# Decoder layer on one core: additions of the norms moved off GpSimd, decay terms spread once per half group, the high half of two chunks as a product

## The edit

GpSimd keeps only the power of each norm. The addition of eps goes to VectorE, right behind the aggregation of the variances, and for the rms norm to ScalarE, behind the sums of squares. The decay terms are laid out so that the high and low parts of half a group stand side by side, and one spread of 128x2048 takes the place of two of 128x1024. The high half of chunks 2 and 3 of the hidden values was the maximum of the float32 values with themselves, rounded to float16 on the way out; it is now their product with a bfloat16 one.

```diff
-        adt_hi = sb("adt_hi", [P, 2 * HEADS, L], F32R)
-        adt_lo = sb("adt_lo", [P, 2 * HEADS, L], F32R)
+        adt = sb("adt", [P, 2 * 2 * HEADS, L], F32R)
...
-                for n, dst in ((1, adt_hi), (2, adt_lo)):
-                    col = dta_g[p][:, n, 2 * HEADS * h:2 * HEADS * (h + 1)]
-                    pool.affine_select(out=dst[:, :, :], in_=col.unsqueeze(2).to_broadcast([P, 2 * HEADS, L]),
-                                       compare_op=ALU.is_ge, fill=0.0, base=0,
-                                       pattern=[[0, 2 * HEADS], [1, L]], channel_multiplier=-1
-                                       ).then_inc(sem("adt"), 1)
-
-            def inv_sqrt(n, src, name_in, count, name_out, done_count):
+                cols = dta_g[p][:, GT * HEADS * (1 + h):GT * HEADS * (2 + h)]
+                pool.affine_select(out=adt[:, :, :], in_=cols.unsqueeze(2).to_broadcast([P, GT * HEADS, L]),
+                                   compare_op=ALU.is_ge, fill=0.0, base=0,
+                                   pattern=[[0, GT * HEADS], [1, L]], channel_multiplier=-1
+                                   ).then_inc(sem("adt"), 1)
+
+            def inv_sqrt(n, name_in, count, name_out):
 
                 wait(pool, name_in, count)
-                pool.tensor_tensor(var_e[n][:, :], src, eps4[:, :], ALU.add).then_inc(sem(name_out + "_e"), 1)
-                wait(pool, name_out + "_e", done_count)
                 pool.tensor_tensor(rstd[n][:, :], var_e[n][:, :], minus_half[:, :], ALU.pow).then_inc(sem(name_out), 1)
...
             def norm_y(g, p):
-                inv_sqrt(2, ss[:, :], "sumsq", GT * (g + 1), "rms", g + 1)
+                inv_sqrt(2, "sumsq_e", g + 1, "rms")
...
# ScalarE, behind the four sums of squares
+                wait(act, "sumsq", GT * (g + 1))
+                act.activation(var_e[2][:, :], ss[:, :], ACT.Identity, bias=eps4[:, 0:1]).then_inc(sem("sumsq_e"), 1)
...
# VectorE, first and second norm
                 wait(dve, f"stats{n}", GT * (g + 1))
-                wait(dve, f"rstd{n}_e", g)
+                wait(dve, f"rstd{n}", g)
                 wait(dve, f"shift{n}", g)
                 dve.sem_inc(sem("gate"), 1)
                 for t in range(GT):
                     ins = v.bn_aggr(mv[n][:, t, :], stats[n][:, t, :])
                 ins.then_inc(sem(f"mv{n}"), 1)
+                wait(dve, f"mv{n}", g + 1)
+                v.tensor_tensor(var_e[n][:, :], mv[n][:, :, 1], eps4[:, :], ALU.add).then_inc(sem(f"var{n}"), 1)
...
# VectorE, expert step
-                v.tensor_tensor(h[:, 2:4, 0, :], wide[:, 2:4, :], wide[:, 2:4, :], ALU.max
-                                ).then_inc(sem("hid_high2"), 1)
+                v.tensor_tensor(h[:, 2:4, 0, :], wide[:, 2:4, :],
+                                ones16[:, 0:1].unsqueeze(2).to_broadcast([P, NF - 2, STEP]), ALU.mult).then_inc(sem("hid_high2"), 1)
...
# VectorE, last norm
                 ins.then_inc(sem("mv2"), 1)
+                dve.wait_ge(sem("mv2"), f + 1)
+                v.tensor_tensor(var_e[f % TOTALS][:, :], mv[f % TOTALS][:, :, 1], eps4[:, :], ALU.add
+                                ).then_inc(sem("var2"), 1)
...
# TensorE
-                    wait(pe, "adt", 4 * g + 2 * (t // 2) + 2)
+                    wait(pe, "adt", 2 * g + t // 2 + 1)
...
-                    mm(segs[t % 2][:, :], after[:, :], adt_hi[:, hs, :], start=True, stop=False)
-                    mm(segs[t % 2][:, :], after[:, :], adt_lo[:, hs, :], start=False, stop=True
+                    mm(segs[t % 2][:, :], after[:, :], adt[:, hs, :], start=True, stop=False)
+                    mm(segs[t % 2][:, :], after[:, :], adt[:, 2 * HEADS + hs.start:2 * HEADS + hs.stop, :], start=False, stop=True
                        ).then_inc(sem("seg"), 1)
```

More of the change, by code:

```diff
@@ L155, in decoder_layer @@
         alog = sb("alog", [P, HEADS])
-        a_exp = sb("a_exp", [P, HEADS])
+        a_exp = sb("a_exp", [P, GT * HEADS])
         wq_s = sb("wq_s", [P, D])
@@ L268, in decoder_layer @@
         x2_back = [w[:, :, :].bitcast(F32).rearrange("p j (h c) -> p (j h) c", c=GT * D) for w in (conv_hi, conv_lo)]
-        dta = sb("dta", [P, 3, SEQS * HEADS])
-        dta_g = [sb(f"dta_g{p}", [P, 3, GT * HEADS]) for p in range(2)]
+        dta = sb("dta", [P, GROUPS, 3 * GT * HEADS])
+        dta_dt = dta[:, :, 0:GT * HEADS]
+        dta_hi, dta_lo = (dta[:, :, GT * HEADS:3 * GT * HEADS].rearrange(
+            "p g (h n c) -> p g h n c", n=2, c=2 * HEADS)[:, :, :, n, :] for n in range(2))
+        dta_g = [sb(f"dta_g{p}", [P, 3 * GT * HEADS]) for p in range(2)]
         xT_g = [sb(f"xT_g{p}", [P, GT, L]) for p in range(2)]
@@ L693, in norm_y @@
             def norm_y(g, p):
-                inv_sqrt(2, ss[:, :], "sumsq", GT * (g + 1), "rms", g + 1)
+                inv_sqrt(2, "sumsq_e", g + 1, "rms")
             def norm_a(g, p):
                 wait(pool, "x1", g)
-                inv_sqrt(0, mv[0][:, :, 1], "mv0", g + 1, "rstd0", g + 1)
+                inv_sqrt(0, "var0", g + 1, "rstd0")
             def norm_b(b, p):
                 wait(pool, "x2", b)
-                inv_sqrt(1, mv[1][:, :, 1], "mv1", b + 1, "rstd1", b + 1)
+                inv_sqrt(1, "var1", b + 1, "rstd1")
             def send_rows(c_, p, t):
@@ L739, in _ @@
             for f in range(GROUPS):
-                inv_sqrt(f % TOTALS, mv[f % TOTALS][:, :, 1], "mv2", f + 1, "rstd2", f + 1)
+                inv_sqrt(f % TOTALS, "var2", f + 1, "rstd2")
         @block.scalar
@@ L761, in _ @@
             act.activation(dtw[:, 2, :], dtw[:, 1, :], ACT.Exp).then_inc(sem("dt_act"), 1)
-            act.activation(a_exp[:, :], alog[:, :], ACT.Exp).then_inc(sem("dt_act"), 1)
+            act.activation(a_exp[:, :].rearrange("p (s h) -> p s h", h=HEADS),
+                           alog[:, :].unsqueeze(1).to_broadcast([P, GT, HEADS]), ACT.Exp).then_inc(sem("dt_act"), 1)
             act.wait_ge(sem("dt_done"), 3)
@@ L1034, in _ @@
             dve.wait_ge(sem("dt_done"), 10)
-            v.scalar_tensor_tensor(dta[:, 0, :], dtw[:, 0, :], 0.0, dtw[:, 7, :], ALU.max, ALU.add
+            by_group = lambda n: dtw[:, n, :].rearrange("p (g k) -> p g k", g=GROUPS)
+            by_half = lambda n: dtw[:, n, :].rearrange("p (g h c) -> p g h c", g=GROUPS, h=2)
+            v.scalar_tensor_tensor(dta_dt, by_group(0), 0.0, by_group(7), ALU.max, ALU.add
                                    ).then_inc(sem("dt_done"), 1)
@@ L1038, in _ @@
             dve.wait_ge(sem("dt_act"), 2)
-            v.scalar_tensor_tensor(dt3[:, 1, :, :], dta[:, 0, :].rearrange("p (s h) -> p s h", h=HEADS), -1.0,
-                                   a_exp[:, :].unsqueeze(1).to_broadcast([P, SEQS, HEADS]), ALU.mult, ALU.mult
+            v.scalar_tensor_tensor(by_group(1), dta_dt, -1.0,
+                                   a_exp[:, :].unsqueeze(1).to_broadcast([P, GROUPS, GT * HEADS]), ALU.mult, ALU.mult
                                    ).then_inc(sem("dt_done"), 1)
             dve.wait_ge(sem("dt_done"), 12)
-            v.tensor_copy(dta[:, 1, :].bitcast(F32R), dtw[:, 1, :]).then_inc(sem("dt_done"), 1)
+            v.tensor_copy(dta_hi.bitcast(F32R), by_half(1)).then_inc(sem("dt_done"), 1)
             dve.wait_ge(sem("dt_done"), 13)
-            v.tensor_tensor(dta[:, 2, :].bitcast(F32R), dtw[:, 1, :], dta[:, 1, :], ALU.subtract
+            v.tensor_tensor(dta_lo.bitcast(F32R), by_half(1), dta_hi, ALU.subtract
                             ).then_inc(sem("dt_done"), 1)
@@ L1062, in group_dt @@
             def group_dt(g, p):
-                wait(dve, "adt", 4 * (g - 1))
-                v.tensor_copy(dta_g[p][:, :, :], dta[:, :, bass.ds(GT * HEADS * g, GT * HEADS)]
+                wait(dve, "adt", 2 * (g - 1))
+                v.tensor_copy(dta_g[p][:, :], dta[:, bass.ds(g, 1), :].rearrange("p g k -> p (g k)")
                               ).then_inc(sem("dta_g"), 1)
@@ L1111, in times_dt @@
                     wait(dve, "x_turned", 2 * g + h + 1)
-                    dtc = dta_g[p][:, 0, 2 * HEADS * h:2 * HEADS * (h + 1)]
+                    dtc = dta_g[p][:, 2 * HEADS * h:2 * HEADS * (h + 1)]
                     v.tensor_tensor(xdt[:, 2 * h:2 * h + 2, :].rearrange("p t (h n) -> p (t h) n", n=HD),
```

## The computation

```python
x = layernorm(x + mixer(x))        # conv, silu, decay, state recurrence, gate, rms norm, projection
x = layernorm(x + attention(x, ctx_1024))
x = layernorm(x + experts(x))      # 16 experts, the best 4 of each token, gelu between two products
def _layernorm(x, axis=-1, eps=1e-05):
    m = jnp.mean(x, axis=axis, keepdims=True)
    v = jnp.var(x, axis=axis, keepdims=True)
    return (x - m) / jnp.sqrt(v + eps)
# in the mixer
decay = jnp.exp(A[None, :] * dt_t)
y = y * jax.lax.rsqrt(jnp.mean(y * y, axis=-1, keepdims=True) + EPS) * norm_w
```

## Where the time went without the edit

| | |
|---|---|
| time, median of 3 runs | 587.21 us (586.98 to 588.17) |
| the profiled execution's own time, its span | 586.31 us, 584.6 us |
| TensorE busy | 487.9 us (83%) |
| VectorE busy | 443.9 us (76%) |
| ScalarE busy | 369.1 us (63%) |
| GpSimd busy | 386.8 us (66%) |

### Its profile

One profiled execution on the slowest core, in us unless ns is written; L12 is line 12 of the kernel. 1 busy time (PEld: TensorE's weight loads), 2 busy tenths in 40 slices (PEclk: granted clock), 3 DMA queues, 4 the chain that ended last, 5 costly groups with the idle time before them and its releaser, 6 DMA issues. The chain is left out here.

```text
span 584.6 us, 15221 instructions
## 1 busy us (share of the span) xinstructions
PE 487.9 (83%) x4476; PEld 420.1 (72%) x4476; DVE 443.9 (76%) x1140; ACT 369.1 (63%) x859; POOL 386.8 (66%) x406
## 2 busy tenths in 40 slices
PE   3678898989999798988478998999999989893491
PEld 3657786878778686877457887889998989792230
DVE  1668889898989899797747999878787767582174
ACT  0445768587767668666559866778787777581035
POOL 6013524688878688887658777777777777777152
PEclk9999999989999899989769899999999999897696
DMA  7030303151413223231348354466655676682793
GB/s 281 21 102 4 116 19 119 38 160 43 135 63 107 89 88 121 68 98 47 105 80 126 77 139 96 141 101 160 165 146 106 151 162 144 138 177 104 289 337 93
DMA packets 97895, 69.55 MB, mean 119 GB/s; under 512 B 71770, under 2 KB 82658, under 8 KB 96673
## 3 DMA queue, kind: packets, MB, share of 16 engines
q1 hardware_dynamic: 83538, 47.02, 30.4%
q0 software_dynamic: 8768, 17.07, 11.3%
q10 hardware_dynamic: 5520, 4.59, 2.5%
HBM read 28.49 MB, written 23.35 MB: 89 GB/s over the span
## 5 line engine op out<-in xcount | busy, mean ns | idle before, releaser
L726 POOL DMA_INDIRECT parts_dram<-arena x144 | 155.8, 1082 | 43.9 <-issue 38.7
L713 POOL DMA_INDIRECT rows_dram<-rows,pos x128 | 134.0, 1047 | 46.1 <-issue 35.9
L923 ACT ACTIVATE arena<-bank,b_s 128x256 f32<-128x256 f32 (+1 forms) x320 | 123.9, 445 | 46.2 <-PE bank L1498 32.1
L1748 PE MATMUL bank<-w_all,arena 128*128 x512 | 99.8, 221 | 7.1 <-DVE arena L1413 4.2
L1749 PE MATMUL bank<-w_all,arena 128*128 x512 | 99.0, 221 | 0.0
L1750 PE MATMUL bank<-w_all,arena 128*128 x512 | 98.5, 220 | 0.0
L1422 DVE TENSOR_TENSOR arena<-bank,arena 128x256 f32<-128x256 f32 x72 | 30.5, 423 | 43.6 <-PE bank L1750 38.8
L1748 PEld LDWEIGHTS bank<-w_all,arena 128*128 128x128 f16 x512 | 50.2, 98 | 10.6 <-issue 9.0
L1749 PEld LDWEIGHTS bank<-w_all,arena 128*128 128x128 f16 x512 | 50.2, 98 | 2.5 <-issue 0.2
L674 POOL TENSOR_SCALAR_AFFINE_SELECT adt_hi<-dta_g 128x1024 fp32r<-128x1024 f32 x16 | 21.6, 1349 | 43.7 <-DVE dta_g L1065 32.6
L1750 PEld LDWEIGHTS bank<-w_all,arena 128*128 128x128 f16 x512 | 50.4, 98 | 0.0
(11 more groups left out here) (282 smaller groups left out, 1504.0 us busy)
## 6 DMA issues: line engine op xcount, KB each, us to landing
rows<-w_all SPq DMA_DIRECT2D x16, 512.0 KB
arena<-parts_dram SPq DMA_DIRECT2D x8, 1024.0 KB, 7.1
w_stage<-in_w1T_dram SPq DMA_DIRECT2D x16, 256.0 KB, 3.9
w_stage<-in_w2T_dram SPq DMA_DIRECT2D x16, 256.0 KB, 2.6
parts_dram<-arena POOLq DMA_INDIRECT x144
arena<-in_xT_dram SPq DMA_DIRECT2D x4, 512.0 KB, 6.5
xT_g<-in_xT_dram SPq DMA_DIRECT2D x8, 256.0 KB, 3.2
arena<-in_x_dram SPq DMA_DIRECT2D x8, 256.0 KB, 2.9
```

Of the source, the lines that this page charges most:

```text
L713: pool.indirect_dma_start(rows_dram, bass.IndirectOffsetOnAxis(ap=pos[p][:, n:n + 1], axis=0), rows[p][:, t, k, :], None).then_inc(sem(f"r ...
L726: pool.indirect_dma_start(parts_dram, bass.IndirectOffsetOnAxis(ap=dst, axis=0), y_s[j % Y_RING][:, h, :], None, bounds_check=limit, oob_i ...
L923: ins = act.activation(hid[p][:, f, n * width:(n + 1) * width], banks[2 * p + f // 2][:, at:at + width], ACT.Gelu, bias=b1_s[:, bass.ds(e, ...
L1748: mm(ps, hd[:, f, 1, rows_of_h], w2[:, f, 0, :], start=(f == 0), stop=False)
```

## A guess before measuring

VectorE's fixed order and the products between its steps bound the loop, GpSimd having slack. Loop +3, last stage +0.5 and the chain before the experts -1 gave +2.5 us: 589.5 us, range 585.0 to 593.5.

## On the chip

Change in run time: +3.1%.

The change made the kernel slower: 604.85 us (median of 4, 603.21 to 608.14) against 587.1 us (584.75 to 588.17), a ratio of 1.0311 with a 95% interval of 1.0277 to 1.0346. That is 17.75 us. The profiled execution took 605.55 us, its span is 603.8 us.

The account below looks back on a forecast made before the run.

Parts of the forecast that it names:

- The sign: Whole kernel: slower by 2.5 us, with a chance of 0.53 for slower, 0.25 for faster, 0.22 for within 0.2%.
- the danger: Loop: VectorE operations with two SBUF inputs stand until GpSimd's spread ends; a joined one of 2.1 us holds them longer.
- the term for the holds: Loop: the joined spread holds VectorE about 1 us longer in perhaps half the groups; 0.3 us a group after the 60%.
- slack that does no harm: Loop: GpSimd, busy 23.98 of a 32 us period, has slack; losing three additions a group brings little back.
- 60% of the additions and holds: Loop: this share of both reaches the period, 0.3 + 0.3 us over 8 groups, 5 us at most, 3 likely.
- The price of the additions: Loop: two additions on VectorE, each some 0.16 us plus a drain of about 0.1, cost 0.5 us a group.
- The product: High half of the hidden values: nothing expected from this edit; it takes 685 ns, like the subtractions beside it.
- the last stage: Last stage: VectorE's sum stretches the power; the period of 3.28 us stays or grows by up to 0.2, 0 to 1 us.
- The gain of 1 us ahead of the experts: Last group's chain before the experts: shorter paths gain about 1 us.

## Review

### Why the prediction was wrong

The main cause: VectorE was held by GpSimd's spreads of the decay terms, 10 to 12 us more than before. Between the copies of groups 1 and 7 the loop grew from 188.8 to 204.8 us, and the time in which VectorE's operations stood beyond their usual length from 11.6 to 23.8 (21.9, counted by single instructions). The joined spread alone, with all additions left where they were, took 601.24 us (ratio 1.0207), with as much held time as the whole change (23.6 us). Exchanging two parts of GpSimd's order, so that the first spread falls beside operations that it doesn't hold, took the changed kernel from 604.85 us to 590.77 us (ratio 1.0031 to the kernel before), with no work removed. That exchange removed 16.5 us of held time, more than the change had added.

- **The sign and the cause were named, the size was not.** The prediction was +2.5 us, 589.5 us, range 585.0 to 593.5, and it called the spread the danger. The time was 604.85 us.
- **The step that failed: the term for the holds, 0.3 us a group.** It took a joined spread to hold VectorE 1 us longer in perhaps half the groups, at the first spread alone. Before, a first spread held the shift about 0.9 us in most groups. After the change it held the weight subtractions about 1.8 us or more in seven of eight groups. The second spread had no term at all, and it held the carry addition in five groups (in two before). In the five periods that have all parts, copy to first tap grew by 0.87 us and the carry addition by 0.63 us on average: 1.5 us a period.
- **GpSimd's shorter path was taken for slack that does no harm.** The loop had no term for it. With the additions gone from GpSimd, a first spread starts up to 0.4 us earlier against VectorE's order in some groups and meets the second of two weight subtractions, where it had met the shift behind them. With the additions moved and two spreads as before, the kernel took 600.61 us; the joined spread with the additions left in place took 601.24 us. Alone they cost 13.5 and 14.2 us and together 17.75, since both fill the same stretch: about 3.2 us from copy to first tap in most groups with either alone or both, against about 2.3. In two of the five full groups of the kernel after the spread starts no earlier than before (1.07 us after the copy against 0.97) and the subtraction is held even so, 2.91 us for 0.69; why stays open.
- **That 60% of the additions and holds reach the period was wrong too.** The added holds (12.2 us, or 10.3 by single instructions) and the additions (six periods of 0.47 us, 2.8) make 13 to 15 of the 16.0 us by which the loop grew. Part of the rest is a wait of VectorE: over five periods the v product came 0.65 us later after the routing logits, of which 0.54 came back at a later wait for TensorE. In five of six groups of the kernel after (the last one, at the lower clock in every run, left out), TensorE's granted clock was at the lower of its two levels (1.2 instead of 2.4 GHz) in the products ahead of it, and the v product came 3.45 or 3.47 us after the logits; before, it came after 2.05 to 3.47 us.
- **The price of the additions was right, as far as it can be read.** I gave 0.5 us a group; the parts with the first and the second norm grew by 0.20 and 0.27 us. With the additions moved, two spreads, and the rms norm's power ahead of the first spread, the kernel took 588.27 us, ratio 0.9986: there 8.1 us less held time than before made up for the additions and whatever else they brought.
- **The product and the last stage came as forecast.** The product takes 684 ns, the maximum took 685 (the subtractions beside it took 686 and 684, not 685 and 686 as I wrote). The Trainium skill (VectorE: DVE Perf Modes, in the section on the TRN2 errata) gives (N+151)/0.96 ns for a float32 `tensor_tensor` addition, 691 ns for 512 elements, and the trace agrees within 1%. The last stage's period went from 3.28 to 3.24 us, with the power stretched from 1.01 to 1.39 us by the sum beside it.
- **The gain of 1 us ahead of the experts is not shown.** From the last copy to the first expert product it took 63.3 us before and 62.4 after, but 66.4 with the joined spread alone and 64.4 with the additions moved and two spreads. Behind the last expert step 2.5 us were lost that had no term.

The mechanism stood in the trace ahead of the change: a shift of 0.16 us took 1.08, a carry addition 2.01, each ending with a spread. The Trainium skill (SBUF — State Buffer, "SBUF: two separate sides") describes the port pair that VectorE and GpSimd share as an exclusive lock, "not a bandwidth split", taken for the whole instruction by a VectorE operation with two SBUF inputs, where GpSimd's operation reads SBUF as the spread does, or by the GpSimd operation. The traces agree that one stands while the other runs: the carry addition waited through a spread of 2.01 us, the reciprocal with one input beside it took its usual 0.17 us, and six taps with an input in PSUM took 4.51 us through a spread against 4.49. What I left out is that such a hold depends on when the two meet, to a few tenths of a microsecond, and that the edit moved both sides.

Left open: how much of the loss the lower clock makes by itself. With the first z product moved into TensorE's wait, the clock stayed up in most groups and the kernel took 601.39 us (ratio 1.0236 against 1.0311), but the carry addition was also held less; and the exchange on GpSimd that took 590.77 us kept the clock up as well. The clock isn't needed for a loss of this size: with the joined spread alone the k product, right behind TensorE's wait, ran at the upper clock in six of six groups (the last one left out), and 14.2 us were lost. Open too is what the exchange would give the kernel before, which had 11.6 us of held time itself; so the 14.1 us that it gave back are not all the change's own loss.

### What to carry to other kernels

Where two engines hold each other, list each long GpSimd instruction with the VectorE operations of two SBUF inputs that run within a microsecond of it, and ask of every edit what it moves onto what; an edit that only makes GpSimd faster can start its next instruction in the wrong place, and a few tenths of a microsecond are enough. Put long GpSimd instructions beside VectorE operations that read PSUM or have one input. Joining two GpSimd instructions saves their fixed cost but takes away the gap in which the other engine can get in (it doesn't always).

### What the runs showed of the hardware that was not expected

- Pieces don't always let VectorE in. With four spreads of 128x512, a pair of weight subtractions took 1.72 us in one group and 3.91 us in another, where the four pieces (2.39 us) ran without a gap.
- The hold works in both directions, and it doesn't grow with the held operation's size: a 128x16 addition stood 1.7 us, and GpSimd's power of 128x4 went from 1.01 to 1.39 us beside a 0.69 us sum.
- A spread of 128x2048 took 2.00 us where it ran alone, the two of 128x1024 took 2.13 us together, and four of 128x512 took 2.39 us. Joining saves about 0.13 us of GpSimd's time a half group, 2 us in all.
